# RWKV block, two layers: the pieces of a slot stand in another order on TensorE, VectorE and ScalarE

## The chip, the cores and the metric

The kernel runs on one core of one Trainium2 chip. The metric is the device time of one execution in microseconds (us), lower is better. Engines are named as in the profile: PE is TensorE, DVE is VectorE, ACT is ScalarE, POOL is GpSimd, SP is SyncE, which here only issues transfers.

## What is computed

Two RWKV layers over 16 sequences of 112 tokens with 512 channels (32 heads of 16). In short, for one layer:

```
xa  = layernorm(x); sx = shift(xa) - xa
xxx = tanh((xa + sx*maa_x) @ maa_w1) @ maa_w2            # five mixes
xm_j = xa + sx*(maa_stack_j + xxx_j)                     # j = k, w, v, r, g
w = exp(-exp(decay + tanh(xm_w @ td_w1) @ td_w2)); r, k, v = projections; g = silu(xm_g @ Wg)
per head and token:  a = k v^T;  out = r (u*a + s);  s = a + w*s
x1 = x + (groupnorm(out)*gn_w + gn_b) * g @ Wo
xc = layernorm(x1); xk, xr = mixes of xc with its shift
x  = x1 + sigmoid(xr @ Wfr) * (relu(xk @ Wfk)^2 @ Wfv)
```

Everything is float32. The layer norms are summed over the 128 partitions by matmuls with a matrix of 1/512 (`norm_sums`), in both kernels alike.

## The kernel before

Two sequences are one step; there are 8 steps per layer and 16 in all. The work of a step is cut into pieces (short functions such as `key_mm`, `mix_add`, `w_norm`), and a software pipeline of 20 slots runs them: in slot s the engines work on the scan of step s, on the projections of step s + 1 and the first norm of step s + 2 (pieces whose names begin with `a_`, `lora_`, `mix_`), and on the head norm, output projection and feed-forward part of steps s - 1 and s - 2 (`w_`, `wo_`, `c_`, `fk_`, `fr_`, `fv_`). `do(piece, step, ...)` writes the piece only if the step exists. Each engine has a function `slot(s)` that lists its pieces in order by hand; an engine works through its list strictly in that order, and each piece first waits on semaphores for what it reads and for the buffer it writes. Nothing else sets the order. The lists of POOL and SP are loops of their own.

The scan is the heart of a slot. There are 16 tiles (two value channels of one sequence pair, 128x896). For each, POOL writes key times value into one of 8 tiles of `ring` (a small copy, L474, and a product of two SBUF tensors, L476); DVE runs `scan(s, i)` in place (L724; one input is the decay in PSUM, `ps_d`), then `read(s, i)`, the product with the receptance (L731); PE sums pairs of tiles over the key dimension (`sum_mm`, L578) into `ps_w`. POOL begins a tile when DVE's `read` two tiles earlier is done:

```
if n >= 2:
    pool.wait_ge(read_done, n - 1)
```

ACT copies the decay of one sequence into `ps_d` (`spread(s, b)`), before scan 0 and again before scan 8. The decay comes from `decay_mm` on PE (two small products with `decay_tanh` of ACT between them), `decay_exp` and `decay_out` on ACT. The five mixes are `mix_mm` on PE, then `mix_mul` (one input in PSUM) and `mix_add` (both inputs in SBUF) on DVE. The other pieces of DVE that read two tensors from SBUF are `c_key_in`, `c_receptance_in`, `bonus_key`, `w_norm`, `c_gate`, `c_gated`, `c_out`, `a_norm`, `a_shift`, `lora_in_add`, `c_residual`, `c_norm` and `read` itself. PE's products with 512x512 weights (`key_mm`, `value_mm`, `receptance_mm`, `gate_mm`, `wo_mm`, `fk_mm`, `fr_mm`, `fv_mm`) share the PSUM tile `ps_x` in turns.

Of the kernel before, what the change touches and what calls it, by code (L numbers as in the profile page):

```python
# [111 lines left out]
def rwkv_kernel(nc, x_in, att_in, ffn_in, s0_in, par_a, par_g, par_c, u_in, lora_in, wa_in, wc_in, con_in, out,  # L112
                x_mid, v_chan, v_head, o_head, g_mid):
    ctx = ExitStack()
    with ctx:
# [366 lines left out]
        def _(pe):  # L482
# [149 lines left out]

            def slot(s):

                do(key_mm, s + 1)
                do(mix_mm, s + 1, 3)
                do(fk_mm, s - 2)
                do(sum_mm, s, 0)
                do(value_mm, s + 1)
                do(mix_mm, s + 1, 4)  # L640
                do(sum_mm, s, 1)
                do(fr_mm, s - 2)
                do(fv_mm, s - 2)
                do(sum_mm, s, 2)
                do(bonus_key_mm, s)
                do(a_mean_mm, s + 2)
                do(receptance_mm, s + 1)
                do(sum_mm, s, 3)
                do(a_var_mm, s + 2)
                do(wo_mm, s - 1)  # L650
                do(sum_mm, s, 4)
                do(bonus_mm, s)
                do(gate_mm, s + 1)
                do(sum_mm, s, 5)
                do(c_mean_mm, s - 1)
                do(lora_mm, s + 2)
                do(mix_mm, s + 2, 0)
                do(c_var_mm, s - 1)
                do(sum_mm, s, 6)
                do(mix_mm, s + 2, 1)  # L660
                do(decay_mm, s + 2)
                do(mix_mm, s + 2, 2)
                do(sum_mm, s, 7)

            pe.wait_ge(con_in_s, 16)
            for s in range(FIRST_SLOT, LAST_SLOT + 1):
                slot(s)
# [3 lines left out]
        def _(dve):  # L671
# [144 lines left out]

            def slot(s):

                do(scan, s, 0)
                do(mix_mul, s + 1, 2)  # L820
                do(mix_add, s + 1, 2)
                do(w_mean, s - 1)
                do(read, s, 0)
                do(scan, s, 1)
                do(c_key_in, s - 2)
                do(w_centre, s - 1)
                do(read, s, 1)
                do(scan, s, 2)
                do(c_receptance_in, s - 2)
                do(read, s, 2)  # L830
                do(scan, s, 3)
                do(mix_mul, s + 1, 3)
                do(w_var, s - 1)
                do(read, s, 3)
                do(scan, s, 4)
                do(mix_add, s + 1, 3)
                do(w_reciprocal, s - 1)
                do(read, s, 4)
                do(scan, s, 5)
                do(w_norm, s - 1)  # L840
                do(bonus_key, s)
                do(read, s, 5)
                do(scan, s, 6)
                do(mix_mul, s + 1, 4)
                do(mix_add, s + 1, 4)
                do(read, s, 6)
                do(scan, s, 7)
                do(a_centre, s + 2)
                do(bonus_value, s)
                do(read, s, 7)  # L850
                do(scan, s, 8)
                do(c_gate, s - 1)
                do(c_gated, s - 2)
                do(read, s, 8)
                do(scan, s, 9)
                do(c_out, s - 2)
                do(a_reciprocal, s + 2)
                do(read, s, 9)
                do(scan, s, 10)
                do(a_norm, s + 2)  # L860
                do(read, s, 10)
                do(scan, s, 11)
                do(read, s, 11)
                do(scan, s, 12)
                do(a_shift, s + 2)
                do(c_residual, s - 1)
                do(read, s, 12)
                do(scan, s, 13)
                do(lora_in_add, s + 2)
                do(c_centre, s - 1)  # L870
                do(read, s, 13)
                do(scan, s, 14)
                do(read, s, 14)
                do(mix_mul, s + 2, 0)
                do(mix_add, s + 2, 0)
                do(scan, s, 15)
                do(c_reciprocal, s - 1)
                do(c_norm, s - 1)
                do(mix_mul, s + 2, 1)
                do(read, s, 15)  # L880
                do(mix_add, s + 2, 1)

            nc.vector.memset(eps[:, :], EPS).then_inc(eps_set, 1)
            nc.vector.memset(decay, 0.0).then_inc(zero_set, 1)
# [1 line left out]
            for s in range(FIRST_SLOT, LAST_SLOT + 1):  # L886
                slot(s)
# [3 lines left out]
        def _(act):  # L891
# [219 lines left out]
            for s in range(FIRST_SLOT, LAST_SLOT + 1):
                slot(s)
# [96 lines left out]
```

## Time and profile before

| | us |
|---|---|
| median of 3 runs (lowest, highest) | 1572.12 (1571.62, 1575.75) |
| the profiled execution's own time | 1572.09 |
| its span, first to last instruction | 1570.3 |
| DVE busy | 1345.8 (86%) |
| PE busy | 1334.4 (85%) |
| ACT busy | 633.7 (40%) |
| POOL busy | 579.8 (37%) |

The span begins with about 97 us in which no scan can run yet, and ends with about 83 us after the last scan. Between them lie 16 slots with scans; the slots of steps 2 to 13 have all their pieces. A share of busy time over the whole span mixes these stages, so the tables below cut the span at the first scan of a slot. DVE's busy time holds time in which an instruction has begun and is held up inside.

### The profile page before, as it was taken

What the parts mean: (1) busy time and instruction counts of PE and PEld (TensorE: products, weight loads), DVE (VectorE), ACT (ScalarE), POOL (GpSimd) and SP (SyncE); (2) the same over time, 40 slices, a digit from 0 to 9 for tenths busy, and PEclk for the clock granted to TensorE, in tenths of its full rate; (3) what the DMA queues carried; (4) which work ended last, traced back from release to release, by engine and by line L of the source; (5) the groups of instructions that cost most, each with busy time, mean ns of one, the idle gap of its engine ahead of it and who ended that gap; (6) DMA issues with size and microseconds to landing.
All of it is one profiled execution on the core that took longest, in us unless ns stands there. A gap on an engine that the chain in (4) does not pass through costs nothing.

```text
span 1570.3 us, 22233 instructions
## 1 busy us (share of the span) xinstructions
PE 1334.4 (85%) x8384; PEld 1160.6 (74%) x8384; DVE 1345.8 (86%) x1027; ACT 633.7 (40%) x1182; POOL 579.8 (37%) x516
## 2 busy tenths in 40 slices
PE   5887878989898897989899898989989798986576
PEld 3765667868687786968788696868878696865375
DVE  2369799999989899989989989998999999898921
ACT  2312235353353545334454434435353533524233
POOL 0035343344344343443434434343433433354300
PEclk9998989999999999999999999999999999988788
DMA  7235363635545364765546284553636354464310
GB/s 305 81 96 155 104 173 82 174 106 155 142 120 164 84 178 121 234 183 137 160 106 199 71 239 136 135 159 99 177 84 174 98 146 138 116 170 136 87 47 12
DMA packets 257434, 215.24 MB, mean 137 GB/s; under 512 B 107184, under 2 KB 240432, under 8 KB 255024
## 3 DMA queue, kind: packets, MB, share of 16 engines
q1 hardware_dynamic: 205104, 191.81, 43.1%
q10 hardware_dynamic: 52224, 22.02, 5.4%
q8 instruction: 66, 1.08, 0.3%
q14 instruction: 40, 0.33, 0.1%
HBM read 177.05 MB, written 36.70 MB: 136 GB/s over the span
## 4 chain that ended last, share of the span: by engine, by line
DVE 47%; PE 32%; issue 10%; ACT 8%; ACTq 2%; DMA 1%; DVEq 0%; SPq 0%
DVE ring L724 18%; PE ps_x L495 16%; DVE ring L731 9%; PE ps_m L513 4%; PE ps_m L528 4%; DVE xm L711 3%; PE ps_m L486 3%; PE ps_w L578 2%; PE ps_x L537 2%; ACT wdec L893 2%; ACTq L978 2%; ACT L893 2%; DVE std_a L682 2%; DVE xk L801 1%; DVE xn_a L686 1%
## 5 line engine op out<-in xcount | busy, mean ns | idle before, releaser
L724 DVE TENSOR_TENSOR_SCAN ring<-ps_d,ring 128x896 f32<-128x896 f32 x256 | 514.9, 2011 | 33.3 <-ACT ps_d L893 33.3
L476 POOL TENSOR_TENSOR ring<-key,v_rep 128x888 f32<-128x888 f32 x256 | 531.1, 2075 | 30.3 <-DMA v_rep<-v_chan 30.0
L474 POOL COPY ring<-s 128x8 f32<-128x8 f32 x256 | 60.6, 237 | 870.4 <-DVE ring L731 823.4
L731 DVE TENSOR_TENSOR ring<-ring,rec 128x896 f32<-128x896 f32 x256 | 285.0, 1113 | 1.4
L578 PE MATMUL ps_w<-ring,con 128*32 128x224 f32 x2048 | 129.9, 373 | 41.2 <-DVE ring L731 41.1
L893 ACT ACT_TABLE_LOAD x94 | 120.6, 1283 | 90.4 <-PE ps_x L495 46.9
L528 PE MATMUL ps_m<-lor,lora 128*128 128x224 f32 x640 | 139.1, 360 | 12.7 <-ACT lor L893 10.1
L495 PE MATMUL ps_x<-xk,w_fk 128*128 128x224 f32 x512 | 108.5, 373 | 42.1 <-DVE xk L801 42.1
L528 PEld LDWEIGHTS ps_m<-lor,lora 128*128 128x128 f32 x640 | 117.2, 190 | 29.2 <-ACT lor L893 16.3
L495 PEld LDWEIGHTS ps_x<-xk,w_fk 128*128 128x128 f32 x512 | 101.6, 202 | 50.2 <-DVE xk L801 48.8
L711 DVE TENSOR_TENSOR xm<-ps_m,sx 128x896 f32<-128x896 f32 x80 | 85.8, 1072 | 48.7 <-PE ps_m L528 48.7
L578 PEld LDWEIGHTS ps_w<-ring,con 128*32 128x32 f32 x2048 | 55.3, 112 | 96.2 <-issue 43.3
L495 PE MATMUL ps_x<-o_ch,w_o 128*128 128x224 f32 x512 | 104.3, 364 | 6.6 <-DVE o_ch L779 6.6
L513 PE MATMUL ps_m<-xm,lora 128*96 128x224 f32 x256 | 66.5, 425 | 50.6 <-DVE xm L696 50.6
L495 PEld LDWEIGHTS ps_x<-o_ch,w_o 128*128 128x128 f32 x512 | 100.3, 197 | 8.7 <-DVE o_ch L779 7.8
L495 PE MATMUL ps_x<-xr,w_fr 128*128 128x224 f32 x512 | 102.1, 358 | 0.0
L495 PE MATMUL ps_x<-xm,w_v 128*128 128x224 f32 x512 | 101.8, 357 | 0.0
L495 PEld LDWEIGHTS ps_x<-xm,w_g 128*128 128x128 f32 x512 | 96.9, 190 | 5.6 <-issue 5.6
L495 PE MATMUL ps_x<-xm,w_k 128*128 128x224 f32 x512 | 100.9, 355 | 0.0
L495 PEld LDWEIGHTS ps_x<-xr,w_fr 128*128 128x128 f32 x512 | 96.7, 192 | 5.6 <-issue 5.4
L495 PEld LDWEIGHTS ps_x<-xm,w_v 128*128 128x128 f32 x512 | 96.3, 191 | 5.9 <-issue 5.7
L716 DVE TENSOR_TENSOR xm<-xm,xa 128x896 f32<-128x896 f32 x80 | 98.9, 1236 | 1.7
(82 smaller groups left out, 1990.9 us busy)
## 6 DMA issues: line engine op xcount, KB each, us to landing
v_rep<-v_chan SPq DMA_DIRECT2D x1024, 112.0 KB, 2.7
v_chan<-v_x ACTq DMA_DIRECT2D x16, 448.0 KB, 3.2
v_head<-v_x ACTq DMA_DIRECT2D x32, 224.0 KB, 5.3
v_bh<-v_head SPq DMA_DIRECT2D x16, 448.0 KB, 4.1
g_mid<-gate ACTq DMA_DIRECT2D x16, 448.0 KB, 3.0
gate<-g_mid SPq DMA_DIRECT2D x16, 448.0 KB, 4.0
o_head<-o_bh SPq DMA_DIRECT2D x16, 448.0 KB, 2.6
o_ch<-o_head SPq DMA_DIRECT2D x16, 448.0 KB, 4.5
```

The costliest lines, as they stand in the source:

```text
L474: nc.gpsimd.tensor_copy(tile_of(i)[:, :, :, 0], s0[p][:, :, b, jp * PAIR:(jp + 1) * PAIR]).then_inc(kv_done, 1)
L476: nc.gpsimd.tensor_tensor(tile_of(i)[:, :, :, 1:T], over_pair(key[p], b, 0, T - 1), v_rep[:, n % VRING].rearrange("p q (j t) -> p q j t", ...
L486: mm = nc.tensor.matmul(ps[:, 0:N], mean_w, cols(src, c), start=(c == 0), stop=(c == CH - 1))
L495: mm = nc.tensor.matmul(chunk(ps_x, m), w[:, c, m * P:(m + 1) * P], cols(src, c), start=(c == 0), stop=(c == CH - 1))
L513: mm = nc.tensor.matmul(ps_m[0:ROWS, 0, m * N:(m + 1) * N], w1[:, c, m * ROWS:(m + 1) * ROWS], cols(sq_a, c), start=(c == 0), stop=(c == C ...
L528: mm = nc.tensor.matmul(chunk(ps_m, m), w2[:, j, m * P:(m + 1) * P], lor[:, (j // 3) * N:(j // 3 + 1) * N], start=True, stop=True)
L578: mm = nc.tensor.matmul(ps_w[32 * q:32 * q + 32, kk // 2, (kk % 2) * N:(kk % 2 + 1) * N], sel[:, 2 * b + th, :], two[:, :, q, :, th * TH:( ...
L711: tt(pair(xm[n % 2]), halves(ps_m), pair(sx), ALU.mult).then_inc(mix_read, 1)
L716: tt(by_seq(xm[n % 2][:, :]), by_seq(xm[n % 2][:, :]), now(xa), ALU.add).then_inc(xm_ready, 1)
L724: nc.vector.tensor_tensor_scan(state, decay, state, 0.0, ALU.mult, ALU.add).then_inc(scanned, 1)
L731: tt(tile_of(i), tile_of(i), over_pair(rec[parity(s)], i // PER_SEQ, 0, T), ALU.mult).then_inc(read_done, 1)
L893: return nc.scalar.activation(o, i, f, **kw)
```

## The change

In `slot(s)` of PE, DVE and ACT the same pieces stand in another order. Pieces that stood at the end of slot s for step s + 2 (on PE and DVE `mix 1`, `decay_mm` and `mix 2`; on ACT `decay_out`) now stand at the head of the next slot, as step s + 1; PE's last `sum_mm` and DVE's last `read` of a step too. `spread(s, 0)` goes from the head of slot s to the end of the slot ahead. No instruction is added or removed, no wait inside a piece is altered, and the programs of POOL and SP are the same. The whole list of ACT, and the places of the others that the text speaks of:

```diff
             def slot(s):                       # PE
 
+                do(mix_mm, s + 1, 1)
+                do(decay_mm, s + 1)
+                do(sum_mm, s - 1, 7)
+                do(mix_mm, s + 1, 2)
                 do(key_mm, s + 1)
                 do(mix_mm, s + 1, 3)
                 do(fk_mm, s - 2)
...
-                do(mix_mm, s + 2, 1)
-                do(decay_mm, s + 2)
-                do(mix_mm, s + 2, 2)
-                do(sum_mm, s, 7)
...
             def slot(s):                       # DVE
 
+                do(mix_mul, s + 1, 1)
+                do(read, s - 1, 15)
+                do(mix_add, s + 1, 1)
                 do(scan, s, 0)
-                do(mix_mul, s + 1, 2)
-                do(mix_add, s + 1, 2)
                 do(w_mean, s - 1)
                 do(read, s, 0)
                 do(scan, s, 1)
+                do(mix_mul, s + 1, 2)
+                do(w_centre, s - 1)
+                do(mix_add, s + 1, 2)
                 do(c_key_in, s - 2)
-                do(w_centre, s - 1)
                 do(read, s, 1)
...
             def slot(s):                       # ACT
 
-                do(spread, s, 0)
+                do(own_factors, s - 2)
                 do(c_affine, s - 2)
                 do(key_parts, s - 2)
+                do(w_square, s - 1)
                 do(key_keep, s + 1)
                 do(receptance_parts, s - 2)
+                do(decay_out, s + 1)
                 do(c_relu, s - 2)
                 do(c_key, s - 2)
-                do(w_square, s - 1)
+                do(w_deviation, s - 1)
                 do(value_keep, s + 1)
                 do(value_store, s + 1)
-                do(w_deviation, s - 1)
                 do(c_receptance, s - 2)
                 do(fv_keep, s - 2)
                 do(spread, s, 1)
                 do(c_affine_heads, s - 1)
+                do(a_square, s + 2)
                 do(rec_keep, s + 1)
-                do(a_square, s + 2)
                 do(a_deviation, s + 2)
                 do(wo_keep, s - 1)
                 do(a_affine, s + 2)
+                do(lora_in_scale, s + 2)
                 do(gate_keep, s + 1)
+                do(lora_tanh, s + 2)
+                do(c_square, s - 1)
+                do(c_deviation, s - 1)
                 do(gate_store, s + 1)
-                do(lora_in_scale, s + 2)
-                do(own_factors, s - 1)
-                do(c_square, s - 1)
-                do(lora_tanh, s + 2)
-                do(c_deviation, s - 1)
+                do(spread, s + 1, 0)
                 do(decay_tanh, s + 2)
                 do(decay_exp, s + 2)
-                do(decay_out, s + 2)
```

ACT at the end of a full slot before: `lora_tanh` (lor), a table load and `c_deviation` (xn_a), a table load and `decay_tanh` (std_a), `decay_exp` and `decay_out` (wdec), then `spread` (ps_d) and the first piece of the next slot.

```order
128 L893 ACTIVATE lor<-ps_m 96x448
129 L893 ACT_TABLE_LOAD
130 L893 ACTIVATE xn_a<-ps_m,eps 128x224
131 L893 ACT_TABLE_LOAD
132 L893 ACTIVATE std_a<-ps_x 64x224
133 L893 ACTIVATE wdec<-ps_x,pa 128x224 x4
134 L893 ACTIVATE wdec<-wdec 128x448 x2
135 L893 ACTIVATE ps_d<-wdec 128x8x111
136 L893 ACTIVATE xc<-ffn_st 128x8
```

The same place of the changed kernel:

```order
125 L893 ACTIVATE lor<-ps_m 96x448
126 L893 ACTIVATE xk<-xn_c 128x896
127 L893 ACT_TABLE_LOAD
128 L893 ACTIVATE xn_a<-ps_m,eps 128x224
129 L988 DMA g_mid<-gate 128x896
130 L893 ACTIVATE ps_d<-wdec 128x8x111
131 L893 ACT_TABLE_LOAD
132 L893 ACTIVATE std_a<-ps_x 64x224
133 L893 ACTIVATE wdec<-ps_x,pa 128x224 x4
134 L893 ACTIVATE own<-pc 128x8
```

`spread` has moved ahead of the table load, `decay_tanh` and `decay_exp`, and `decay_out` is no longer among them.

ACT in the first third of a slot before: the feed-forward activations (xn_a), `w_square` (bonus), `value_keep` (v_x) and the three transfers of `value_store`, then a table load and `w_deviation` (ostd).

```order
155 L893 ACTIVATE xn_a<-ps_x 128x448 x2
156 L893 ACTIVATE xn_a<-xn_a 128x896
157 L893 ACTIVATE bonus<-o_bh 128x896
158 L893 ACTIVATE v_x<-ps_x 128x448 x2
159 L975 DMA v_chan<-v_x 128x8x112
160 L978 DMA v_head<-v_x 128x8x56 x2
161 L893 ACT_TABLE_LOAD
162 L893 ACTIVATE ostd<-ovar,eps 128x56
```

And in the changed kernel:

```order
155 L893 ACTIVATE wdec<-wdec 128x448 x2
156 L893 ACTIVATE xn_a<-ps_x 128x448 x2
157 L893 ACTIVATE xn_a<-xn_a 128x896
158 L893 ACT_TABLE_LOAD
159 L893 ACTIVATE ostd<-ovar,eps 128x56
160 L893 ACTIVATE v_x<-ps_x 128x448 x2
161 L975 DMA v_chan<-v_x 128x8x112
162 L978 DMA v_head<-v_x 128x8x56 x2
```

`w_deviation` now stands ahead of `value_keep` and its transfers, and `decay_out` has come into this part.

DVE around scans 5 and 6 before (the row SCALAR_TENSOR_TENSOR ring<-ps_d,ring is a scan; o_bh is `w_norm`, xm<-xm,xa `mix_add`, ring<-ring,rec `read`):

```order
219 L724 SCALAR_TENSOR_TENSOR ring<-ps_d,ring 128x896
220 L773 TENSOR_TENSOR o_bh<-o_bh,ostd 128x896
221 L738 TENSOR_TENSOR bonus<-key,rec 128x896
222 L731 TENSOR_TENSOR ring<-ring,rec 128x896
223 L724 SCALAR_TENSOR_TENSOR ring<-ps_d,ring 128x896
224 L711 TENSOR_TENSOR xm<-ps_m,sx 128x896
225 L716 TENSOR_TENSOR xm<-xm,xa 128x896
226 L731 TENSOR_TENSOR ring<-ring,rec 128x896
```

And in the changed kernel:

```order
220 L724 SCALAR_TENSOR_TENSOR ring<-ps_d,ring 128x896
221 L711 TENSOR_TENSOR xm<-ps_m,sx 128x896
222 L731 TENSOR_TENSOR ring<-ring,rec 128x896
223 L773 TENSOR_TENSOR o_bh<-o_bh,ostd 128x896
224 L716 TENSOR_TENSOR xm<-xm,xa 128x896
225 L724 SCALAR_TENSOR_TENSOR ring<-ps_d,ring 128x896
226 L731 TENSOR_TENSOR ring<-ring,rec 128x896
```

`w_norm` and `mix_add`, which read two SBUF tensors, stood behind a scan or a `mix_mul`; now both stand behind a `read` and ahead of the next scan.

## Rows read from the trace of the kernel before

**Rows 1.** Stages: us, busy of PE, PEld, DVE, ACT, POOL; PEclk, DMA share, GB/s.

```profile
96.70:172.60 75.90, 58.44 (x382) 47.18 (x381) 67.95 (x49) 18.16 (x32) 36.28 (x32) 0.89 0.47 123
172.60:255.90 83.30, 63.71 (x424) 53.18 (x423) 79.66 (x61) 25.23 (x46) 35.98 (x32) 0.92 0.52 139
255.90:1338.00 1082.10, 974.45 (x6289) 853.93 (x6290) 1008.56 (x769) 476.59 (x890) 436.22 (x385) 0.99 0.52 144
1338.00:1414.50 76.50, 66.94 (x436) 59.11 (x435) 73.61 (x56) 29.81 (x55) 33.34 (x30) 0.94 0.54 149
1414.50:1487.30 72.80, 47.66 (x308) 37.69 (x308) 67.47 (x50) 21.44 (x43) 33.34 (x30) 0.78 0.42 117
```

**Rows 2.** Who DVE waited for: us in total, times, longest.

```profile
DVE xm L711 <- PE ps_m L528: 48.7, 21, 8.3
DVE ostd L768 <- ACT ostd L893: 37.5, 15, 4.3
DVE ring L724 <- ACT ps_d L893: 33.3, 15, 4.4
```

**Rows 3.** Timeline of DVE: start, duration, instruction, idle before and its releaser.

```profile
586.66 1.33 DVE L731 TENSOR_TENSOR ring<-ring,rec 128x896 f32<-128x896 f32 x1
587.92 2.01 DVE L724 TENSOR_TENSOR_SCAN ring<-ps_d,ring 128x896 f32<-128x896 f32 x1
589.85 1.44 DVE L691 TENSOR_TENSOR sx<-xa 128x896 f32<-128x896 f32 x1
...
595.15 1.43 DVE L696 TENSOR_TENSOR xm<-xm,xa 128x896 f32<-128x896 f32 x1
...
602.36 1.09 DVE L711 TENSOR_TENSOR xm<-ps_m,sx 128x896 f32<-128x896 f32 x1 [0.48 <-PE ps_m L528]
603.48 1.72 DVE L716 TENSOR_TENSOR xm<-xm,xa 128x896 f32<-128x896 f32 x1
...
610.63 1.08 DVE L731 TENSOR_TENSOR ring<-ring,rec 128x896 f32<-128x896 f32 x1
611.63 1.08 DVE L716 TENSOR_TENSOR xm<-xm,xa 128x896 f32<-128x896 f32 x1
614.48 2.02 DVE L724 TENSOR_TENSOR_SCAN ring<-ps_d,ring 128x896 f32<-128x896 f32 x1 [1.77 <-ACT ps_d L893]
...
641.88 0.50 DVE L768 RECIPROCAL ostd<-ostd 128x56 f32<-128x56 f32 x1 [2.63 <-ACT ostd L893]
```

**Rows 4.** Timeline of POOL in the same stretch.

```profile
588.28 2.07 POOL L476 TENSOR_TENSOR ring<-key,v_rep 128x888 f32<-128x888 f32 x1
...
602.18 2.07 POOL L476 TENSOR_TENSOR ring<-key,v_rep 128x888 f32<-128x888 f32 x1
611.84 0.92 POOL L474 COPY ring<-s 128x8 f32<-128x8 f32 x1 [7.58 <-DVE ring L731]
612.72 2.10 POOL L476 TENSOR_TENSOR ring<-key,v_rep 128x888 f32<-128x888 f32 x1
```

**Rows 5.** Timeline of ACT: the decay at a slot's end, later `w_deviation`'s table load.

```profile
336.51 1.28 ACT L893 ACT_TABLE_LOAD   x1
340.31 0.35 ACT L893 ACTIVATE std_a<-ps_x 64x224 f32<-64x224 f32 x1 [2.52 <-PE ps_x L537]
...
344.14 0.91 ACT L893 ACTIVATE ps_d<-wdec 128x888 f32<-128x888 f32 x1
...
640.21 1.28 ACT L893 ACT_TABLE_LOAD   x1 [2.18 <-issue]
```

**Rows 6.** Timeline of PE: the two products of `decay_mm`, and a `sum_mm`.

```profile
338.55 1.73 PE L537 MATMUL ps_x<-xm,lora 128*64 128x224 f32 x8
340.71 1.78 PE L544 MATMUL ps_x<-std_a,lora 64*128 64x224 f32 x8 [0.44 <-ACT std_a L893]
...
344.13 0.96 PE L578 MATMUL ps_w<-ring,con 128*32 128x224 f32 x16
```

**Rows 7.** Timeline of DVE: the first scan of the kernel.

```profile
96.69 2.02 DVE L724 TENSOR_TENSOR_SCAN ring<-ps_d,ring 128x896 f32<-128x896 f32 x1 [4.40 <-ACT ps_d L893]
```

More of the change, by code:

```diff
@@ L637, in slot @@
                 do(fk_mm, s - 2)
-                do(sum_mm, s, 0)
                 do(value_mm, s + 1)
                 do(mix_mm, s + 1, 4)
+                do(fr_mm, s - 2)
+                do(sum_mm, s, 0)
+                do(fv_mm, s - 2)
+                do(a_mean_mm, s + 2)
                 do(sum_mm, s, 1)
-                do(fr_mm, s - 2)
-                do(fv_mm, s - 2)
                 do(sum_mm, s, 2)
                 do(bonus_key_mm, s)
-                do(a_mean_mm, s + 2)
                 do(receptance_mm, s + 1)
@@ L650, in slot @@
                 do(wo_mm, s - 1)
+                do(gate_mm, s + 1)
+                do(c_mean_mm, s - 1)
                 do(sum_mm, s, 4)
[L652 to L655, printed above, removed]
                 do(lora_mm, s + 2)
                 do(mix_mm, s + 2, 0)
+                do(bonus_mm, s)
                 do(c_var_mm, s - 1)
+                do(sum_mm, s, 5)
                 do(sum_mm, s, 6)
-                do(mix_mm, s + 2, 1)
-                do(decay_mm, s + 2)
-                do(mix_mm, s + 2, 2)
-                do(sum_mm, s, 7)
             pe.wait_ge(con_in_s, 16)
@@ L824, in slot @@
                 do(scan, s, 1)
+                do(mix_mul, s + 1, 2)
+                do(w_centre, s - 1)
+                do(mix_add, s + 1, 2)
                 do(c_key_in, s - 2)
-                do(w_centre, s - 1)
                 do(read, s, 1)
                 do(scan, s, 2)
+                do(mix_mul, s + 1, 3)
+                do(read, s, 2)
+                do(mix_add, s + 1, 3)
+                do(scan, s, 3)
+                do(w_var, s - 1)
                 do(c_receptance_in, s - 2)
-                do(read, s, 2)
@@ L831, in slot @@
-                do(scan, s, 3)
-                do(mix_mul, s + 1, 3)
-                do(w_var, s - 1)
                 do(read, s, 3)
+                do(bonus_key, s)
+                do(w_reciprocal, s - 1)
                 do(scan, s, 4)
-                do(mix_add, s + 1, 3)
-                do(w_reciprocal, s - 1)
                 do(read, s, 4)
                 do(scan, s, 5)
+                do(mix_mul, s + 1, 4)
+                do(read, s, 5)
                 do(w_norm, s - 1)
-                do(bonus_key, s)
@@ L842, in slot @@
-                do(read, s, 5)
+                do(mix_add, s + 1, 4)
                 do(scan, s, 6)
-                do(mix_mul, s + 1, 4)
-                do(mix_add, s + 1, 4)
                 do(read, s, 6)
                 do(scan, s, 7)
+                do(c_gated, s - 2)
                 do(a_centre, s + 2)
+                do(read, s, 7)
+                do(c_out, s - 2)
+                do(scan, s, 8)
                 do(bonus_value, s)
-                do(read, s, 7)
-                do(scan, s, 8)
+                do(read, s, 8)
@@ L852, in slot @@
                 do(c_gate, s - 1)
-                do(c_gated, s - 2)
-                do(read, s, 8)
                 do(scan, s, 9)
-                do(c_out, s - 2)
-                do(a_reciprocal, s + 2)
                 do(read, s, 9)
                 do(scan, s, 10)
+                do(a_reciprocal, s + 2)
+                do(read, s, 10)
                 do(a_norm, s + 2)
-                do(read, s, 10)
                 do(scan, s, 11)
                 do(read, s, 11)
+                do(c_residual, s - 1)
@@ L864, in slot @@
+                do(a_shift, s + 2)
                 do(scan, s, 12)
-                do(a_shift, s + 2)
-                do(c_residual, s - 1)
+                do(lora_in_add, s + 2)
                 do(read, s, 12)
                 do(scan, s, 13)
-                do(lora_in_add, s + 2)
                 do(c_centre, s - 1)
@@ L872, in slot @@
                 do(scan, s, 14)
+                do(mix_mul, s + 2, 0)
                 do(read, s, 14)
-                do(mix_mul, s + 2, 0)
                 do(mix_add, s + 2, 0)
@@ L878, in slot @@
                 do(c_norm, s - 1)
-                do(mix_mul, s + 2, 1)
-                do(read, s, 15)
-                do(mix_add, s + 2, 1)
             nc.vector.memset(eps[:, :], EPS).then_inc(eps_set, 1)
```

## The prediction, written before the changed kernel ran

> **What bounds the kernel now.** I read the view of stages first, cut at the first scan of a slot [rows 1]. The 12 full slots take 1082.1 us, 90.2 each. In one of them DVE is busy 84.05 (1008.56 / 12) and idle 6.1; PE is busy 81.2 (974.45 / 12) at a clock of 0.99, close to its full level; ACT 39.7 and POOL 36.4 have room. So DVE is the longest program, PE is only 3 us shorter, and the slot is longer than either because the two wait for each other in turn. A change of order can take the 6.1 us, but below about 81 PE takes over.
>
> The view of who waited for whom names DVE's waits [rows 2]: for the mixes of PE, for `w_deviation` of ACT (L768 is `w_reciprocal`), for `spread` of ACT ahead of scan 0. The timeline of DVE shows the three in one slot, 0.48, 1.77 and 2.63 [rows 3], 4.9 together; the rest of the 6.1 is in slots where one of them is longer.
>
> The timeline shows a second loss, which counts as busy. `mix_add` where nothing holds it lasts 1.08 (at 611.63), but `a_shift` directly behind a scan 1.44 (at 589.85), a `read` directly behind a scan 1.33 (at 586.66), and `mix_add` 0 at 603.48 lasts 1.72 [rows 3]. POOL's product ran from 588.28 to 590.35 and from 602.18 to 604.25 [rows 4]: both held-up pieces end about one undisturbed duration after POOL did. Pieces with an input in PSUM, scans among them, show no such stretch. POOL starts when a `read` is done, so its product lies under the next scan and reaches 0.36 us into whatever follows that scan.
>
> **The change, step by step (one full slot).**
>
> *Spread.* Before, ACT did a table load of 1.28, `decay_tanh`, `decay_exp` and `decay_out`, all behind PE, and only then `spread` (0.91) [rows 5]; scan 0 waited 1.77 [rows 3]. Now `spread` waits only for scan 15 and the ready decay. Between scan 15 and the next scan 0 DVE has `c_reciprocal`, `c_norm`, `mix_mul` 1, `read` 15 and `mix_add` 1, five pieces of at least 1.0, against 0.91 plus two handovers. The wait goes. What is late next is `decay_tanh`, behind `spread`; that is a rival below.
>
> *`w_deviation`.* Its table load stood idle 2.18 behind the transfers of `value_store` [rows 5]. It now stands ahead of `value_keep`, so the root follows `w_var` at once, and DVE has `c_receptance_in`, `read` 3 and `bonus_key` (3 us) ahead of `w_reciprocal`. The wait of 2.63 goes. Queued behind it on ACT are `value_keep` and its three transfers; `fr_mm` needs `value_keep`, but `mix_mm` 4 lies between `value_mm` and `fr_mm` on PE, and v's transfers are needed only a slot later.
>
> *First mix.* From `lora_in_add` (start 595.15, 1.43) to `mix_mul` 0 at 602.36 the chain through PE, `lora_tanh` and PE took 5.8 [rows 3]. Before, the last piece between was `read` 14; now `read` 12, scan 13, `c_centre`, `read` 13 and scan 14 stand there, 3 x 1.0 + 2 x 1.93 = 6.9. The wait of 0.48 goes, with 1.1 to spare as long as PE's clock holds.
>
> *POOL's hold.* Before, nine two-input pieces stand directly behind a scan (`c_key_in`, `c_receptance_in`, `mix_add` 3, `w_norm`, `c_gate`, `c_out`, `a_norm`, `a_shift`, `lora_in_add`), two `read`s do, and `mix_add` 0 behind `mix_mul` 0: 9 x 0.36 + 2 x 0.25 + 0.64 = 4.4. After, two pieces (`c_gated`, `lora_in_add`) and four `read`s (4, 6, 9, 11): 2 x 0.36 + 4 x 0.25 = 1.7. The others now stand directly behind a `read`, where POOL wants to start. What that costs is shown once per slot: `mix_add` 1 behind `read` 15 keeps its 1.08, and POOL's small copy grows to 0.92 and its product begins as `mix_add` ends [rows 3, 4]. So one piece behind a `read` costs DVE nothing. The saving is 2.7. Where two such pieces follow one `read` no row shows what the second pays; that happens twice, `w_norm` with `mix_add` 4 and `c_residual` with `a_shift`. The bounds are 0 and one product of POOL, 2.07, each. I take the low end, since DVE starts a piece before the one ahead has ended (611.63 against 610.63 + 1.08), so that POOL finds no gap.
>
> The Trainium skill (SBUF — State Buffer, Who interferes with whom) says that a DVE instruction with two SBUF inputs and a GpSimd instruction that reads SBUF exclude each other, the one that issues first holding the shared ports for its whole length. The rows at 611.63 and 603.48 agree with that rule. It speaks against the change: by it a POOL copy that has asked before the second piece issues would hold that piece up, which is the first rival.
>
> *Cover on PE, SP and POOL.* PE's last `sum_mm` comes later by `decay_mm` (1.73 + 0.44 + 1.78 [rows 6]); POOL needs the ring tiles that it frees only at tile 6 of the next slot, behind `read` 4, five scans and reads of 3 us and the pieces between them later. `gate_store` moves behind `c_deviation`; SP waits for it at its fourth tile, four scans and reads of 3 us into the next slot. Without that cover SP's loads for POOL would be late, at 1 us per us.
>
> *Sum for a slot.* DVE: 84.05 - 2.7 = 81.35. PE: 81.2 and the unavoidable 0.44 between the two products of `decay_mm` = 81.6. I take 81.8, with 0.2 for handovers: 8.4 less than 90.2, 101 in 12 slots.
>
> *Ends.* The first scan waited 4.40 for `spread` [rows 7], now done a slot earlier: -4.4. Slot 0 is idle for 7.95 (75.90 - 67.95), of which I leave 2 for the first mix, as PE has gaps there and a clock of 0.89: -6. Slot 1: idle 3.64 and about half the hold: -5. Slot 14: idle 2.89, hold 1: -4. Slot 15: idle 5.33, of which I take 4.5 [rows 1]. After the last scan I expect no change.
>
> Total: 101 + 4.4 + 6 + 5 + 4 + 4.5 = 125 from 1572.1 of the profiled execution (the median of the runs is 1572.12, so no correction): **1447 us**.
>
> **Rivals.**
>
> *POOL gets in between two pieces.* As above, at `mix_add` 4 and `a_shift`. For it: POOL has waited longest at that moment. Against it: the overlap of DVE's pieces. Price: 2 x 2.1, less 0.6 since the `read` 6 and `lora_in_add` behind the next scan then go free, 3.6 a slot; 12 slots and some 6 in slots 1 and 14: 49, so 1496.
>
> *The hold is not saved.* If POOL's product, pushed back by a piece, reaches as far into what follows the scan, and pieces behind a `read` pay too, only the waits are won: 2.7 x 14 = 38 more, 1485. Against it is the row at 611.63.
>
> *Slower: PE stuck in `decay_mm`.* It now stands near the head of PE's list, and its second product waits for `decay_tanh`, behind `spread`, behind scan 15. `sum_mm` 7, `mix_mm` 2, `key_mm` and all the rest queue behind it. From scan 15's end: 0.91 + 1.28 + 0.35 on ACT, then 1.78 and 0.96 on PE [rows 5, 6], 5.3 until `w_mean` may run; DVE reaches it after five pieces and scan 0, 7.0. So 1.7 to spare, and each us beyond costs 1 us per slot. To end above 1577 it must cost (1577 - 1447) / 14 = 9.3 a slot, that is come 11 us later than worked out; at 12 it gives 1591. The longest wait of ACT at this place is 2.52 [rows 5], so I give it little.
>
> **Numbers.** The forecast 0.55, POOL between pieces 0.22, hold not saved 0.12, stuck `decay_mm` 0.04, and 0.07 for a wait that I have not seen, mostly of a few us a slot. A measurement of this kernel tells about 0.3% from no change. Low end: DVE and PE both at 80.9 a slot, 11 less, and 4 at the ends: 1432. High end: the first rival and a little, 1502. Faster 0.94, same 0.02, slower 0.04.
>
> **What would show it.** In the changed profile: scan 0 and `w_reciprocal` (L768) without waits; full slots of 81 to 82.5 with DVE and PE both busy about 81 and PEclk at 1.00; POOL's copies of 0.9 not once but about nine times a slot (L474); `mix_add` 4 and `a_shift` at 1.1, or near 3.2 if the first rival holds; a first scan near 92. I am wrong if DVE has a new wait of several us: on `mix_mul` 0 or 2, on `a_centre` (PE late), or on `c_gate` (the head outputs' way through memory late).

## The result, and the profile after

The changed kernel takes 1429.42 us (1428.64 to 1431.29, 4 runs) against 1573.15 of the kernel before on the same chip: ratio 0.9087, 95% interval 0.9070 to 0.9103. The forecast was 1447, with 1432 as its low end. The direction holds, and so do the three waits that were to go, but the gain is 141 us in the profiled spans (1570.3 to 1429.5) where 125 were forecast. One of the four runs of the kernel with both of ACT's moves, and two of the four of the first kernel with POOL's constant, lay far above the others of their kernel, and the numbers below leave them out.

Busy time in the changed kernel's profiled execution:

```profile
PE 1298.4 (91%) x8384; PEld 1158.3 (81%) x8384; DVE 1281.7 (90%) x1027; ACT 628.1 (44%) x1182; POOL 688.9 (48%) x516
```

DVE lost 64 us of busy time although it runs the same instructions, and POOL gained 109: what DVE no longer waits out inside its pieces, POOL now waits out, most of it inside its small copies (60.6 to 146.6 in all), the rest inside its products (531.1 to 553.6). The stages, cut at the first scans as in [rows 1], with the same columns:

```profile
89.10:156.90 67.80, 54.95 (x369) 46.68 (x370) 65.73 (x51) 17.97 (x32) 38.72 (x31) 0.90 0.50 134
156.90:232.30 75.40, 64.50 (x441) 55.14 (x443) 75.23 (x62) 27.07 (x47) 42.77 (x33) 0.93 0.58 157
232.30:1205.60 973.30, 951.31 (x6292) 855.74 (x6288) 953.41 (x770) 471.00 (x889) 525.50 (x385) 1.00 0.57 160
1205.60:1280.00 74.40, 67.76 (x457) 61.01 (x448) 72.65 (x56) 31.33 (x61) 40.01 (x32) 0.98 0.55 154
1280.00:1346.60 66.60, 42.35 (x308) 35.11 (x308) 66.15 (x50) 21.71 (x43) 37.20 (x30) 0.84 0.45 128
```

The 12 full slots take 973.3 instead of 1082.1, 9.1 less in each. Split by DVE's column: busy 84.05 to 79.45 (4.6 less), idle 6.1 to 1.65 (4.5 less). Slot 0 gives 8.1 (5.9 idle, 2.2 busy), slot 1 7.9 (3.5 and 4.4), slot 14 2.1 (1.1 and 1.0), slot 15 6.2 (4.9 and 1.3); the first scan comes 7.6 earlier than in [rows 7]. Over all slots DVE's own pieces became 64 us shorter, its idle time 69, and the start 7.6: 141.

The waits of DVE that answer to [rows 2] (us in total, times, longest):

```profile
DVE xn_c L811 <- ACT xk L893: 40.8, 15, 18.4
DVE xm L711 <- PE ps_m L528: 32.9, 9, 8.4
...
DVE ostd L768 <- ACT ostd L893: 6.5, 1, 6.5
```

Scan 0 (L724) waits nowhere; `w_reciprocal` (L768) once, in the drain; the mixes in 9 places, all before slot 1. One wait is new in a usual slot: `c_gated` (L811), 0.94 each time, for ACT's `fv_keep` (xk), which waits for PE's `fv_mm`.

DVE in a usual slot, around the two places where two two-input pieces follow one `read`:

```profile
261.05 1.08 DVE L731 TENSOR_TENSOR ring<-ring,rec 128x896 f32<-128x896 f32 x1
262.05 1.08 DVE L773 TENSOR_TENSOR o_bh<-o_bh,ostd 128x896 f32<-128x896 f32 x1
263.05 1.08 DVE L716 TENSOR_TENSOR xm<-xm,xa 128x896 f32<-128x896 f32 x1
264.05 2.02 DVE L724 TENSOR_TENSOR_SCAN ring<-ps_d,ring 128x896 f32<-128x896 f32 x1
266.10 1.09 DVE L731 TENSOR_TENSOR ring<-ring,rec 128x896 f32<-128x896 f32 x1
...
290.43 1.09 DVE L784 TENSOR_TENSOR x<-x,xr 128x896 f32<-128x896 f32 x1
291.43 1.08 DVE L691 TENSOR_TENSOR sx<-xa 128x896 f32<-128x896 f32 x1
292.43 2.02 DVE L724 TENSOR_TENSOR_SCAN ring<-ps_d,ring 128x896 f32<-128x896 f32 x1
```

And POOL beside it:

```profile
262.26 0.93 POOL L474 COPY ring<-s 128x8 f32<-128x8 f32 x1 [1.69 <-DVE ring L731]
263.14 2.93 POOL L476 TENSOR_TENSOR ring<-key,v_rep 128x888 f32<-128x888 f32 x1
...
290.64 0.93 POOL L474 COPY ring<-s 128x8 f32<-128x8 f32 x1 [1.11 <-DVE ring L731]
291.52 2.92 POOL L476 TENSOR_TENSOR ring<-key,v_rep 128x888 f32<-128x888 f32 x1
```

`w_norm` and `mix_add` 4 last 1.08 each, back to back; POOL's copy lies under the first, and its product, 2.07 where nothing holds it, lasts 2.93 because it waits for the second. It then ends at 266.07, and the `read` behind the scan begins at 266.10: nothing is held.

### The profile page after: what moved, and what is told of

It reads as the page before. It is cut to its first block, busy times and chain, and to the rows that moved or that the text cites. A ratio compares the mean times of both kernels' runs of the same rounds, so it can differ in the third digit from the quotient of the medians.

```text
span 1429.5 us, 22233 instructions
## 1 busy us (share of the span) xinstructions
PE 1298.4 (91%) x8384; PEld 1158.3 (81%) x8384; DVE 1281.7 (90%) x1027; ACT 628.1 (44%) x1182; POOL 688.9 (48%) x516
## 3 DMA queue, kind: packets, MB, share of 16 engines
q8 instruction: 66, 1.08, 0.3%
## 4 chain that ended last, share of the span: by engine, by line
DVE 54%; PE 32%; issue 8%; ACT 3%; DMA 2%; SPq 1%; POOL 0%; DVEq 0%; ACTq 0%; POOLq 0%
PE ps_x L495 27%; DVE ring L724 23%; DVE ring L731 10%; DVE xm L711 4%; DVE xm L716 3%; PE ps_m L528 2%; DVE xn_a L792 2%; DVE std_a L682 2%; DVE x L784 1%; DVE xk L801 1%; SPq L317 1%; DVE sx L691 1%; DVE xm L696 1%; DVE o_bh L757 1%; PE ps_m L513 1%
## 5 line engine op out<-in xcount | busy, mean ns | idle before, releaser
L476 POOL TENSOR_TENSOR ring<-key,v_rep 128x888 f32<-128x888 f32 x256 | 553.6, 2162 | 34.2 <-DMA v_rep<-v_chan 34.0
L724 DVE TENSOR_TENSOR_SCAN ring<-ps_d,ring 128x896 f32<-128x896 f32 x256 | 515.7, 2015 | 0.0
L474 POOL COPY ring<-s 128x8 f32<-128x8 f32 x256 | 146.6, 573 | 616.9 <-DVE ring L731 567.4
L731 DVE TENSOR_TENSOR ring<-ring,rec 128x896 f32<-128x896 f32 x256 | 280.0, 1094 | 2.6
L578 PE MATMUL ps_w<-ring,con 128*32 128x224 f32 x2048 | 119.5, 363 | 10.9 <-DVE ring L731 10.9
L495 PE MATMUL ps_x<-xn_a,w_fv 128*128 128x224 f32 x512 | 100.9, 355 | 0.8 <-ACT xn_c L893 0.8
L495 PE MATMUL ps_x<-xm,w_r 128*128 128x224 f32 x512 | 101.0, 356 | 0.0
L495 PEld LDWEIGHTS ps_x<-xn_a,w_fv 128*128 128x128 f32 x512 | 95.7, 190 | 5.9 <-issue 5.9
L495 PE MATMUL ps_x<-xm,w_g 128*128 128x224 f32 x512 | 99.5, 352 | 0.0
```

The costliest lines, as they stand in the source:

```text
L474: nc.gpsimd.tensor_copy(tile_of(i)[:, :, :, 0], s0[p][:, :, b, jp * PAIR:(jp + 1) * PAIR]).then_inc(kv_done, 1)
L476: nc.gpsimd.tensor_tensor(tile_of(i)[:, :, :, 1:T], over_pair(key[p], b, 0, T - 1), v_rep[:, n % VRING].rearrange("p q (j t) -> p q j t", ...
L495: mm = nc.tensor.matmul(chunk(ps_x, m), w[:, c, m * P:(m + 1) * P], cols(src, c), start=(c == 0), stop=(c == CH - 1))
L578: mm = nc.tensor.matmul(ps_w[32 * q:32 * q + 32, kk // 2, (kk % 2) * N:(kk % 2 + 1) * N], sel[:, 2 * b + th, :], two[:, :, q, :, th * TH:( ...
L724: nc.vector.tensor_tensor_scan(state, decay, state, 0.0, ALU.mult, ALU.add).then_inc(scanned, 1)
L731: tt(tile_of(i), tile_of(i), over_pair(rec[parity(s)], i // PER_SEQ, 0, T), ALU.mult).then_inc(read_done, 1)
```

## The experiments

**Two moves alone, in the kernel before.** Does ACT's new order give the gain by itself? First `spread` alone, then `w_deviation` alone, then both:

```diff
             def slot(s):                       # ACT
-                do(spread, s, 0)
...
+                do(w_deviation, s - 1)
                 do(value_keep, s + 1)
                 do(value_store, s + 1)
-                do(w_deviation, s - 1)
...
                 do(c_deviation, s - 1)
+                do(spread, s + 1, 0)
                 do(decay_tanh, s + 2)
```

> The kernel before with one move on ACT: spread of step s + 1 ahead of decay_tanh at the end of slot s, instead of at the head of the next slot. Waits-add-up theory: the wait of scan 0 (33.3 us in all) goes, nothing else changes: 1573 - 33 = 1540. Theory that PE paces the stretch from c_key_in to a_centre: the same here, since c_key_in and with it fk_mm on PE come earlier too (PE waited 1.8 there): 1540. Rival that decay_tanh, now behind spread, holds up PE: 1573 or more, with a longer wait of PE between the two products of decay_mm.

> The kernel before with one move on ACT: w_deviation ahead of value_keep and its transfers. Waits-add-up theory: the wait of w_reciprocal (37.5 us in all) goes: 1573 - 37 = 1536. Theory that PE paces DVE from c_key_in to a_centre (PE runs dense from fk_mm to a_mean_mm, 31.2 us, DVE took 33.1 with 0.3 to spare at a_centre): the wait only moves to a_centre, 0.3 to 0.5 per slot is won, 1573 - 6 = 1567, and a_centre waits about 2.3 in a full slot.

> Both moves on ACT together, orders of PE and DVE as before. Waits-add-up theory: 1573 - 70 = 1503. Theory that PE paces the stretch from c_key_in to a_centre: 1573 - 39 = 1534, a_centre waits about 2.3 per full slot.

Measured: `spread` 1547.09, ratio 0.9832 (0.9817 to 0.9846), 7 above its expectation; `w_deviation` 1563.21, 0.9934 (0.9915 to 0.9952), near the theory that PE paces DVE there; both 1544.29, 0.9814 (0.9796 to 0.9832), far from waits that add up and 10 above the other theory too. DVE's waits with both moves:

```profile
DVE xm L711 <- PE ps_m L528: 64.6, 22, 8.6
DVE xn_a L678 <- PE ps_m L486: 38.3, 14, 5.4
```

The waits for `w_deviation` and `spread` are gone from the full slots, and `a_centre` (L678) now waits 2.7 a slot for PE, the mixes 15.9 us more in all than in [rows 2]. In the old orders of PE and DVE the waits do not add up: of 141 us ACT's two moves alone give 29.

**POOL's product taken away.** What makes the pieces behind a scan longer? In both kernels POOL writes a constant instead of the product, so the product is left out. Only POOL's small copy still reads SBUF, and writing the constant takes 0.84 where the product took 2.07:

```diff
-                    nc.gpsimd.tensor_tensor(tile_of(i)[:, :, :, 1:T], over_pair(key[p], b, 0, T - 1),
...
+                    nc.gpsimd.memset(tile_of(i)[:, :, :, 1:T], 0.5).then_inc(kv_done, 1)
```

In the kernel before:

> The kernel before, but POOL fills each tile of the ring with a constant instead of the product of key and value: the product is left out (it reads two SBUF tensors). Theory that POOL's product holds two-input pieces of DVE: the pieces behind a scan fall from 1.44 to 1.09 and reads behind a scan from 1.33 to 1.09, DVE's busy time falls by 4.4 per full slot; of that the part between c_key_in and a_centre is lost to PE, so 2.7 x 14 = 38 are won: 1535 (1511 if all of it counts). Rival that the stretch is DVE's own, behind any scan: durations stay, 1573.

Its profiled span is 1523.4, against 1570.3 of the kernel before. Groups of DVE in the kernel before (the number behind the busy time is the mean in ns):

```profile
L716 DVE TENSOR_TENSOR xm<-xm,xa 128x896 f32<-128x896 f32 x80 | 98.9, 1236 | 1.7
L691 DVE TENSOR_TENSOR sx<-xa 128x896 f32<-128x896 f32 x16 | 23.1, 1442 | 4.3 <-ACT xa L893 4.3
```

The same groups with the constant (lines two lower):

```profile
L714 DVE TENSOR_TENSOR xm<-xm,xa 128x896 f32<-128x896 f32 x80 | 86.9, 1087 | 1.7
L689 DVE TENSOR_TENSOR sx<-xa 128x896 f32<-128x896 f32 x16 | 17.1, 1070 | 4.3 <-ACT xa L891 4.3
```

In a full slot DVE's busy time is 79.57 instead of 84.05. So it is POOL's product that lengthens the pieces, by 4.5 a slot. The Trainium skill (SBUF — State Buffer, Who interferes with whom) says that a DVE instruction with two SBUF inputs contends with a GpSimd instruction that reads SBUF and not with one that only writes it. For the first half, 1442 ns against 1070 agrees. For the second this kernel shows little, since the constant is written under the scan, before the piece behind it begins; in the next one POOL writes it from 425.59 to 426.42, beside `mix_add` 4 (from 425.52), and `mix_add` 4 keeps its 1.08.

In the changed kernel:

> The changed kernel, where POOL writes a constant into the ring tiles instead of the product (the product is left out), so that it reads nothing from SBUF there. Theory, that no hold is left in the changed kernel: VectorE's busy time of a full slot stays within 0.7 of 79.4 and the time between 1418 and 1431 us, as much as the pieces' 1.08 comes down to 1.07. Rival, that the 1.7 us a slot of hold, which the prediction left over, are there: VectorE's busy time falls to 77.7 a slot.

1426.0, ratio 0.9058 (0.9038 to 0.9078), as its theory had it. One usual slot of it, and one of the changed kernel, in the columns of [rows 1]; first without the product:

```profile
394.72:475.21 80.49, 79.06 (x532) 71.21 (x524) 79.38 (x65) 39.22 (x75) 22.00 (x33) 1.00 0.54 150
```

```profile
393.22:473.70 80.48, 79.06 (x532) 71.22 (x524) 79.37 (x65) 39.21 (x75) 43.91 (x33) 1.00 0.53 150
```

POOL's work is halved and nothing on DVE changes, 79.38 against 79.37. In a usual slot of the changed kernel no hold is left that costs DVE busy time.

**Parts of the change undone, in the changed kernel.** First, five pieces put back behind a scan, four in the same way as this one:

```diff
                 do(read, s, 10)
-                do(a_norm, s + 2)
                 do(scan, s, 11)
+                do(a_norm, s + 2)
                 do(read, s, 11)
```

> The changed kernel, except that five two-input pieces of VectorE (mix_add 3, w_norm with mix_add 4 behind it, c_out, c_gate, a_norm) stand directly behind a scan again and no longer directly behind a read. Theory of the hold: POOL's product then starts with the read's end, runs under the scan and 0.36 us into the piece, so each of the five lasts about 1.44 instead of 1.08 and a full slot has about 1.5 us more of VectorE's busy time, of which c_gated's wait of 0.94 can take a part: 0.6 to 1.5 us in each of some 14 slots, 1437 to 1450 us. Rival, that the changed kernel's shorter pieces come of something else than where they stand: the five stay at 1.08 and the time at 1429.

1476.08, ratio 0.9377 (0.9359 to 0.9395): 47 us lost, beyond both expectations. The five did lengthen by 0.3 to 0.35 each, some 26 us in all. But the busy time grew by 52 (1281.7 to 1333.6), since a piece that was not moved doubled:

```profile
L691 DVE TENSOR_TENSOR sx<-xa 128x896 f32<-128x896 f32 x16 | 38.3, 2397 | 6.9 <-ACT xa L893 5.4
```

`a_shift` went from 1085 to 2397 ns. To tell why, the two halves apart: four pieces without `a_norm`, and `a_norm` alone.

> As the kernel with five pieces put back behind a scan, but with a_norm left where the changed kernel has it, behind a read: four pieces stand behind a scan. Theory: the four last about 1.43 instead of 1.08 (4 x 0.35 x 15 = 21 us of busy time), the wait at c_gated gives back up to 9, and a_shift stays at 1.08, since ScalarE has xa in time: 1441 to 1450 us. Rival, that the long a_shift of the five-piece kernel comes of the other four pieces: a_shift stays near 2.4 and the time above 1462 us.

> The changed kernel with a_norm alone put behind scan 11 instead of ahead of it. Theory: a_norm pays the hold (0.35), and ScalarE's a_affine, now later by a scan, is not done when c_residual ends; the wait of a_shift of about 0.1 us is enough for POOL's product to begin first, and a_shift lasts up to 2.9 instead of 1.08 in some 12 slots: 0.35 x 15 + 1.8 x 12 = 27 us of busy time, 1448 to 1458 us. Rival, that a short wait of VectorE lets nothing in: 1429 to 1436 us.

Without `a_norm` 1445.89, ratio 0.9192 (0.9175 to 0.9209), `a_shift` at 1085 ns, as expected; `a_norm` alone 1458.24, ratio 0.9270 (0.9251 to 0.9289), at the upper end of its expectation. The timeline of DVE with `a_norm` alone behind its scan:

```profile
542.67 1.46 DVE L686 TENSOR_TENSOR xn_a<-xn_a,std_a 128x896 f32<-128x896 f32 x1
544.05 1.08 DVE L731 TENSOR_TENSOR ring<-ring,rec 128x896 f32<-128x896 f32 x1
545.05 1.08 DVE L784 TENSOR_TENSOR x<-x,xr 128x896 f32<-128x896 f32 x1
546.26 2.89 DVE L691 TENSOR_TENSOR sx<-xa 128x896 f32<-128x896 f32 x1
```

POOL and ACT of the same kernel there, in two fences:

```profile
545.26 0.93 POOL L474 COPY ring<-s 128x8 f32<-128x8 f32 x1 [2.08 <-DVE ring L731]
546.14 2.06 POOL L476 TENSOR_TENSOR ring<-key,v_rep 128x888 f32<-128x888 f32 x1
```

```profile
544.28 1.96 ACT L893 ACTIVATE xa<-xn_a,pa 128x224 f32<-128x224 f32 x4
```

ACT finishes xa at 546.24, and DVE, which would have begun `a_shift` at 546.05, begins at 546.26. In the gap POOL's product starts, at 546.14, and `a_shift` stands until it is over: a wait of 0.2 costs 2 in all. The same is seen in every full slot of this kernel but one: the gap was 0.21 or 0.22, and `a_shift` lasted 2.9. In the one other (at 635.61) there was no gap, and POOL, late from a transfer, had no product to begin; `a_shift` lasted 1.09. That is the forecast's first rival, POOL between two pieces. It exists, but only when the second piece is late. The Trainium skill (SBUF — State Buffer, Who interferes with whom) has it that the order of issue decides who blocks; the rows agree in both directions: here DVE is held (2.89), in the changed kernel POOL (2.92).

Next, `w_deviation` back behind `value_keep` and its transfers, and, in another kernel, `spread` of the first sequence back at the head of the slot:

> The changed kernel with w_deviation back behind value_keep and the three transfers of value_store on ScalarE. Theory: w_reciprocal waits about 5 us in each full slot, c_gated's wait of 0.94 goes with it, and about 4.4 us a slot are lost over 14 slots: 1490 us. Rival, that TensorE paces the slot and VectorE's wait only moves from one piece to another, as it did when w_deviation alone was moved in the kernel before: under 1 us a slot, 1430 to 1443 us.

> The changed kernel with spread for the first sequence back at the head of the slot on ScalarE, behind decay_exp. Theory: scan 0 waits about 1.5 us in each of 15 slots, and the first scan of the kernel comes 2 to 3 us later: 1451 to 1455 us. Rival, that the wait takes the place of c_gated's 0.94 and of TensorE's own lag: 0.6 us a slot, 1436 to 1440 us.

`w_deviation`: 1488.43, ratio 0.9463 (0.9446 to 0.9481), a usual slot 84.2. `spread`: 1454.78, ratio 0.9245 (0.9227 to 0.9264), a usual slot 81.9. Both came as their theories had it. DVE's waits in the first, then in the second:

```profile
DVE ostd L768 <- ACT ostd L893: 72.6, 15, 9.2
```

```profile
DVE ring L724 <- ACT ps_d L893: 24.8, 15, 3.7
```

`w_deviation` is worth 59 us in the new order and 10 in the old: the same move, but what is late next differs.

**What sets 80.5 a slot.** In the changed kernel PE is busy for 79.1 of a usual slot and waits three times: 0.44 between the products of `decay_mm`, 0.63 ahead of `mix_mm` 0, 0.21 ahead of `a_var_mm`:

```profile
441.26 1.78 PE L486 MATMUL ps_m<-xm,con 128*128 128x224 f32 x8 [0.21 <-ACT xm L893]
461.38 1.78 PE L528 MATMUL ps_m<-lor,lora 128*128 128x224 f32 x8 [0.63 <-ACT lor L893]
471.65 1.78 PE L544 MATMUL ps_x<-std_a,lora 64*128 64x224 f32 x8 [0.44 <-ACT std_a L893]
```

The first attempt fills these waits with `sum_mm` pieces (`decay_out_mm` is the second product of `decay_mm`, split off):

```diff
             def slot(s):                       # PE
                 do(mix_mm, s + 1, 1)
                 do(decay_mm, s + 1)
+                do(sum_mm, s - 1, 6)
+                do(decay_out_mm, s + 1)
...
                 do(receptance_mm, s + 1)
+                do(sum_mm, s, 2)
...
                 do(lora_mm, s + 2)
+                do(sum_mm, s, 5)
                 do(mix_mm, s + 2, 0)
...
-                do(sum_mm, s, 5)
-                do(sum_mm, s, 6)
```

> The changed kernel, with three sum_mm of TensorE put where it waits in a full slot: sum_mm 6 of the step ahead between the two products of decay_mm (0.44), sum_mm 5 between lora_mm and mix_mm 0 (0.63), sum_mm 2 behind receptance_mm (0.21). Theory, that TensorE sets the slot as much as VectorE does: VectorE's wait of 0.94 at c_gated shrinks by most of these 1.28, and the time is 1419 to 1424 us. Rival, that VectorE's own busy time of 79.4 is the bound: no change, 1427 to 1431 us, with the wait at c_gated at another piece.

1430.31, ratio 0.9083 (0.9063 to 0.9103), no change. But the rival's reason is not shown by it, for PE only waits elsewhere, again 1.28 a slot: 0.63 at `mix_mm` 1 for ACT's `c_deviation`, and 0.65 at `fk_mm` for DVE's `c_key_in`:

```profile
325.22 6.32 PE L495 MATMUL ps_x<-xk,w_fk 128*128 128x224 f32 x32 [0.65 <-DVE xk L804]
```

So, on top of these edits, `c_key_in` came ahead of `w_centre` and `mix_add` 2 on DVE; and in a second kernel `c_gated` and `a_centre` went behind `read` 7 as well:

```diff
             def slot(s):                       # DVE
                 do(mix_mul, s + 1, 2)
+                do(c_key_in, s - 2)
                 do(w_centre, s - 1)
                 do(mix_add, s + 1, 2)
-                do(c_key_in, s - 2)
...
                 do(scan, s, 7)
+                do(read, s, 7)
                 do(c_gated, s - 2)
                 do(a_centre, s + 2)
-                do(read, s, 7)
-                do(c_out, s - 2)
                 do(scan, s, 8)
+                do(c_out, s - 2)
```

> The changed kernel with TensorE's three sum_mm in its waits, and c_key_in of VectorE ahead of w_centre and mix_add 2 (2 us earlier). Theory: TensorE's wait of 0.65 ahead of fk_mm goes, everything behind it down to fv_mm comes earlier by that, and of c_gated's wait of 0.94 about 0.3 is left: 0.65 us in each of some 14 slots, 1419 to 1423 us. Rival, that VectorE's order from c_gated back to c_gated is paced by something else: 1427 to 1431 us.

> The same, and c_gated and a_centre behind read 7 instead of ahead of it (c_gated 1 us later), c_out behind scan 8. Theory: c_gated waits no longer, the slot comes down to VectorE's busy time of about 79.5, 1.0 us in each of some 14 slots: 1413 to 1418 us. Rival: TensorE, busy for 79.2 of a slot, cannot follow, or the wait of c_gated, now behind a read, lets POOL's product in ahead of it at 2 us a slot: 1425 us or more.

Both missed: 1436.10, ratio 0.9137 (0.9121 to 0.9153), and 1434.65, ratio 0.9126 (0.9106 to 0.9146), slower than the changed kernel. In the second the time is that of its rival, but for another reason: `c_gated` waits no longer, `mix_mul` 0 waits 0.87 a slot for PE instead, and what holds PE up is a wait (1.16 at `fk_mm`, as in the first) and not its own busy time, 79.06 of 80.87. PE in the first:

```profile
735.38 6.29 PE L495 MATMUL ps_x<-xk,w_fk 128*128 128x224 f32 x32 [1.16 <-ACT key L896]
```

The wait at `fk_mm` is longer, and is for ACT's `key_keep`: `w_square` stands ahead of it and waits for `w_centre`, which the edit put 1 us later. The last two kernels take `key_keep` ahead of `w_square`, one from the first of these two kernels, the other from the second, with `sum_mm` 4 also moved behind `lora_mm` and `sum_mm` 5 behind `c_var_mm`:

```diff
             def slot(s):                       # ACT
+                do(key_keep, s + 1)
                 do(w_square, s - 1)
-                do(key_keep, s + 1)
```

> The kernel with c_key_in earlier, and ScalarE's key_keep ahead of w_square, nothing else. Theory: fk_mm's wait of 1.16 goes, TensorE's slot is 79.2 busy and 0.63 waiting, 79.9, c_gated waits about 0.4: 0.6 us less a slot than the changed kernel over 14 slots, 1419 to 1424 us. Rival, as above: 1427 to 1433 us.

> The kernel with c_key_in earlier and c_gated behind read 7, with ScalarE's key_keep ahead of w_square (fk_mm waited for it, 1.16 a slot, because w_square waits for w_centre), sum_mm 4 between lora_mm and mix_mm 0, and sum_mm 5 behind c_var_mm. Theory, that TensorE's waits set the 80.5 of a full slot: with none left both engines run at about 79.5, 1 us less in each of some 14 slots: 1413 to 1419 us. Rival, that 80.5 is a floor that no order passes: 1427 to 1433 us, with a new wait somewhere.

The first: 1423.76, ratio 0.9052 (0.9039 to 0.9065), as expected. The second: 1422.74, ratio 0.9048 (0.9033 to 0.9063), 4 us above its expectation and not below the first by more than their scatter. A usual slot of the first, then of the second:

```profile
393.87:473.63 79.76, 79.05 (x528) 71.19 (x524) 79.57 (x65) 39.44 (x76) 43.87 (x33) 1.00 0.55 152
```

```profile
394.82:474.58 79.76, 79.02 (x532) 71.19 (x524) 79.56 (x65) 39.57 (x75) 43.90 (x33) 1.00 0.56 152
```

80.48 was no floor: a ring of waits set it, from `c_key_in` through `fk_mm`, `fv_mm` and `fv_keep` to `c_gated`. With it open DVE works through, 79.57 of 79.76. But 0.2 of that is a hold again. DVE and POOL around scan 7 in the changed kernel:

```profile
270.06 1.09 DVE L811 SCALAR_TENSOR_TENSOR xn_c<-xn_c,xk 128x896 f32<-128x896 f32 x1 [0.94 <-ACT xk L893]
```

```profile
267.47 2.07 POOL L476 TENSOR_TENSOR ring<-key,v_rep 128x888 f32<-128x888 f32 x1
```

And in the first of the last two kernels:

```profile
430.75 1.35 DVE L814 SCALAR_TENSOR_TENSOR xn_c<-xn_c,xk 128x896 f32<-128x896 f32 x1
```

```profile
429.08 2.07 POOL L476 TENSOR_TENSOR ring<-key,v_rep 128x888 f32<-128x888 f32 x1
```

In the changed kernel `c_gated` waits past the end of POOL's product (269.54); without the wait it begins while the product (until 431.15) still runs, and lasts 1.35. In the second kernel `read` 7 stands there and lasts 1.33, which may be why its further edits win nothing. Both kernels are some 6 us below the changed kernel, 0.4%, the best of the versions measured.

## Why the prediction was right in kind and short in size

Two terms of the slot's sum failed: DVE's 81.35 a slot, where 79.45 was measured, and PE's 81.6, where the usual slot has 79.06 of work and 1.28 of waits. PE's was the larger, so it set the forecast: with the hold priced right and PE's floor as it was read, the sum would still have said 81.8. The terms for the ends were too small as well.

**Spread, `w_deviation`, first mix.** The three waits went as worked out, and undoing the first two brings them back at 1.36 and 4.3 in a usual slot. The prediction took each as worth its own wait; the runs with ACT's moves alone show that this holds only together with PE's and DVE's new lists.

**POOL's hold: mis-sized.** The prediction priced it at 4.4 before and 1.7 after, a saving of 2.7. The 4.4 was right: POOL's constant in the kernel before takes 4.5 off. The measured saving is 4.6 of busy time a slot, and what is left is 0 (79.38 against 79.37 with POOL's product taken away). The step that failed is that the pieces and `read`s still behind a scan would pay. Five of the six do not: the two-input piece behind the `read` ahead of the scan delays POOL's product, but not to more than 0.15 past the scan's end (266.07 ahead of `read` 6 at 266.10). The sixth, `c_gated`, is still exposed to the hold, as scan 7 follows `read` 6 with nothing between; its wait of 0.94 covers it. The term should have followed POOL's product through the new order, not counted pieces behind scans.

**PE's floor: wrong.** The prediction read 81.2 of PE's busy time as work and added 0.44. After, PE is busy for 79.06 in a usual slot. Two usual slots of the kernel before, 89.2 and 90.9 long:

```profile
347.27:436.48 89.21, 80.49 (x526) 70.69 (x525) 84.70 (x65) 39.70 (x75) 36.30 (x32) 1.00 0.50 135
436.48:527.39 90.91, 82.18 (x526) 71.63 (x525) 83.47 (x65) 39.72 (x75) 36.28 (x32) 0.98 0.50 135
...
505.74:510.70 4.96, 4.95 (x16) 3.47 (x16) 4.92 (x4) 0.95 (x1) 2.21 (x2) 0.66 0.42 93
596.64:599.91 3.27, 3.27 (x16) 2.52 (x16) 3.27 (x3) 0.95 (x1) 1.20 (x2) 1.00 0.53 134
```

The last two stretches are `lora_mm` in the longer slot and in another of 89.2. PE there:

```profile
501.45 1.78 PE L486 MATMUL ps_m<-x,con 128*128 128x224 f32 x8 [1.51 <-DVE x L784]
505.74 4.95 PE L513 MATMUL ps_m<-xm,lora 128*96 128x224 f32 x16 [2.51 <-DVE xm L696]
...
596.64 3.27 PE L513 MATMUL ps_m<-xm,lora 128*96 128x224 f32 x16 [2.51 <-DVE xm L696]
```

In some slots `lora_mm`, behind two waits of PE (1.51 and 2.51), took 4.95 instead of 3.27, at a mean granted clock of 0.66, partly at the lower of its two levels; the slot is longer by just that 1.7. The same two waits stand ahead of the 3.27, so they do not always bring it; after the change `lora_mm` has no such waits in a full slot and takes 57.7 in all, not 66.5. So the mean of the 12 slots, 81.2, lies 0.7 above the 80.49 of a usual slot. The rest, 80.49 against 79.06, I can place only in part: two pairs of `sum_mm` now stand back to back in a usual slot and take 1.72 a pair, where two apart take 0.96 each, 0.4 together. What made the other 1.0 stays open.

**New waits.** The prediction left 0.2 for handovers and 0.07 of chance for a wait unseen. `c_gated` costs 0.94 a slot, and in slot 6 `c_residual` waits 5.7 for x from memory (`x_in`). Floor, hold and these together make 9.1 a slot instead of 8.4: 8 of the 16 us.

**The ends: undersized by 8.** The first scan came 7.6 earlier, not 4.4, as the first mix too begins 3.1 earlier (87.11 to 83.98): `lora_in_add` waits 1.67 instead of 3.30, since ACT's `lora_in_scale` no longer stands behind `gate_keep` and its table load, and the rest is in small pieces ahead of it and in the wait for `mix_mm` 0. Slots 0, 1 and 15 gave 8.1, 7.9 and 6.2 where 6, 5 and 4.5 stood: the working left out the hold in slots 0 and 15 and took half of it in slot 1. Slot 14 gave 2.1 of 4, as `c_residual` waits there 0.54 for x and is then held (2.76), like the late `a_shift` above. The drain did not change, as forecast.

**Rivals.** POOL between two pieces did not occur in a usual slot, but is real and sits close: `xa` is done at 290.67, 0.76 us ahead of `a_shift`, and `a_norm` moved behind one scan was enough to bring it. The hold was saved. PE was not stuck in `decay_mm`: its second product waits 0.44 and nothing behind it is late.

## What to carry to other kernels

An engine's busy time holds its holds, and stretches at the lower clock: before a busy sum is taken as a floor, compare its instructions with their shortest durations. Where one engine's instruction holds up another's, follow it through the new order: here a two-input piece directly behind the `read` that releases POOL kept POOL's product waiting, and a piece that was 0.2 us late let it in for its whole length. A wait can also cover a hold, which comes back when the wait is taken away (`c_gated`, 1.35). In a pipeline of several lists one list's new order is worth little by itself (29 of 141 here), and a small move must be followed through every list that it makes late: 2 us earlier on VectorE cost 6 us until one piece of ScalarE had moved too.

## What was not expected of the hardware

POOL's product did not get in between two DVE instructions that followed each other without a gap. Released during `w_norm`, POOL's small copy lasted 0.93 instead of 0.20 and ended at 263.19, at no cost that shows to `mix_add` 4, begun at 263.05 and 1.08 long; the product, begun at 263.14, lasted 2.93 instead of 2.07, as it stood until `mix_add` 4 was over. A gap of 0.2 turned this round: with `a_norm` moved, the product began 0.12 ahead of `a_shift` (546.14 against 546.26), and `a_shift` lasted 2.9 in 12 of 16 slots, 2.15 in one and 1.09 in the other three.
